# Two attention layers: one unrolled schedule with the norms beside the steps, in place of two looped phases

## The diff under test

The two phases with their loops become one unrolled program: every engine walks one list of 768 units (16 times 16, then 16 times 32) and a table of events by unit, with constants in all waits. The norms of batch 1 to 3 of the first layer, and all norms between the layers, become events of the steps: moments and scaling stay on VectorE, the inverse roots are computed on GpSimd by a power of -0.5 and one Newton step where ScalarE took a square root, the normalising of `acc` goes to ScalarE, and the sum with `x` to GpSimd. The transposed rows go through `x_bank` and are kept for two batches rather than four. Ahead of the first step stand only batch 0's rows; `x` is loaded in four parts, and the first projection weights go ahead of the small tables and the output weights. In the first layer the events of `project` for the keys and the query tiles 0 and 1 of the next step move from units 5, 7 and 9 to 4, 6 and 8, so that users of `x_bank` are two units apart; the split of the key weights comes three units after its projection, as against one. The first step of the second layer is run like any other, so its keys and queries are split by GpSimd alone. The clearing of `acc` goes from GpSimd to VectorE. The expert stage keeps its code, but for the names of its buffers.

```diff
+
+
+OWN = (
+    {0: [("project", 3, 0)], 1: [("split_o", 0, -1)], 2: [("project", T_V, 0)],
+     3: [("split_o", 1, -1), ("values", 2, -1)], 4: [("split_o", 2, -1), ("project", T_K, 1)],
+     6: [("turn_v", 0, 0), ("split_o", 3, -1), ("project", 0, 1)], 7: [("values", 3, -1)], 8: [("project", 1, 1)],
+     10: [("output", 0, -1)], 11: [("values", 0, 0)], 12: [("output", 1, -1)], 14: [("project", 2, 1)],
+     15: [("values", 1, 0)]},
+    {0: [("project", 3, 0)], 2: [("project", T_V, 0)], 3: [("split_o", 0, -1)],
+     5: [("turn_v", 0, 0), ("split_o", 1, -1)], 6: [("split_o", 2, -1)], 7: [("split_o", 3, -1), ("values", 3, -1)],
+     9: [("project", T_K, 1)], 11: [("output", 0, -1)], 14: [("output", 1, -1)],
+     15: [("values", 0, 0)], 17: [("project", 0, 1)], 21: [("project", 1, 1)], 23: [("values", 1, 0)],
+     26: [("project", 2, 1)], 31: [("values", 2, 0)]},
+)
...
+JOIN = {3: [("split_o", 0, -1), ("values", 2, -1)]}
+
+
+NORM_INPUT = (("norm_stats", 0, 8), ("norm_gather", 0, 9), ("norm_scale", 0, 9), ("norm_rows", 1, 8),
+              ("rows", 2, 4, 0), ("rows", 2, 8, 1))
+NORM_MIDDLE = (("add_stats", 0, 3), ("add_gather", 0, 4), ("add_scale", 0, 4), ("add_norm", 0, 6), ("add_rows", 0, 8),
+               ("norm_stats", 1, 1), ("norm_gather", 1, 2), ("norm_scale", 1, 2), ("norm_rows", 1, 6),
+               ("rows", 2, 4, 0), ("rows", 2, 8, 1), ("keep_rows", 2, 11))
+NORM_MIDDLE_B = (("add_stats", 0, 6), ("add_gather", 0, 7), ("add_scale", 0, 7), ("add_norm", 0, 10),
+                 ("add_rows", 0, 16), ("norm_stats", 1, 5), ("norm_gather", 1, 6), ("norm_scale", 1, 6),
+                 ("norm_rows", 1, 12), ("rows", 2, 5, 0), ("rows", 2, 19, 1), ("keep_rows", 2, 23))
+
+
+def schedule():
+
+    found = {}
+    for step in range(STEPS + 1):
+        table = dict(OWN[layer(step)])
+        if step == FIRST:
+            table.update(JOIN)
+        for u, events in table.items():
+            for kind, which, d in events:
+                of = step + d
+                if 0 <= of < STEPS and (step < STEPS or d < 0):
+                    found.setdefault(start_of(step) + u, []).append((kind, which, of))
+    for b in range(B):
+        beside = [(NORM_INPUT, b - 1)] if b else []
+        beside.append((NORM_MIDDLE, B - 1) if b == 0 else (NORM_MIDDLE_B, B + b - 1))
+        for table, window in beside:
+            for kind, g, u, *which in table:
+                found.setdefault(start_of(G * window + g) + u, []).append(
+                    (kind, which[0] if which else 0, (b, window >= B - 1)))
+    return found
+
+
+EVENTS = schedule()
+LAST_SLOT = max(EVENTS) + 2
+FIRST_TILES = (T_K, 0, 1, 2)
+TILE_ORDER = (T_K, 0, 1, 2, 3, T_V)
+
+
+def splits_at(n):
+
+    late = [(which, of + 1) for kind, which, of in EVENTS.get(n - 3, []) if kind == "project" and which == T_K]
+    soon = [(which, of + 1) for kind, which, of in EVENTS.get(n - 1, []) if kind == "project" and which != T_K]
+    return [(which, of) for which, of in late + soon if of < STEPS]
+
+
...
-        phases = [
-            Phase(0, D1, wa_in, oa_in, {
-                0: [("project", 3, 0)], 1: [("split_o", 0, -1)], 2: [("project", T_V, 0)],
-                3: [("split_o", 1, -1)], 4: [("split_o", 2, -1)], 5: [("project", T_K, 1)],
-                6: [("turn_v", 0, 0), ("split_o", 3, -1)], 7: [("project", 0, 1)], 9: [("project", 1, 1)],
-                10: [("output", 0, -1)], 12: [("output", 1, -1)], 14: [("project", 2, 1)]}),
-            Phase(1, D2, wb_in, ob_in, {
-                0: [("project", 3, 0)], 2: [("project", T_V, 0)], 3: [("split_o", 0, -1)],
-                5: [("turn_v", 0, 0), ("split_o", 1, -1)], 6: [("split_o", 2, -1)], 7: [("split_o", 3, -1)],
-                9: [("project", T_K, 1)], 11: [("output", 0, -1)], 14: [("output", 1, -1)],
-                17: [("project", 0, 1)], 21: [("project", 1, 1)], 26: [("project", 2, 1)]}),
-        ]
 
...
-        def steps(eng, slot, ph):
-
-            def step(s, parity, of, upto=ph.units):
-                for u in range(upto):
-                    slot(s, parity, u, of)
-            step(0, 0, (0, 1))
-            with eng.Fori(0, (STEPS - 2) // 2) as pair:
-                step(2 * pair + 1, 1, (-1, 0, 1))
-                step(2 * pair + 2, 0, (-1, 0, 1))
-            step(STEPS - 1, 1, (-1, 0))
-            step(STEPS, 0, (-1,), max(u for u, ev in ph.slots.items() if any(e[2] == -1 for e in ev)) + 1)
...
+            load_w(0)
...
+            for b in range(1, B):
+                sp.dma_start(x[:, tiles_of(b), :], x_v[:, tiles_of(b), :]).then_inc(x_loaded[b], 16)
+            load_wo(0)
+            cleared_rows = slot_rows.rearrange("(p r) h -> p (r h)", p=P)
+            sp.wait_ge(w_ready, PROJ)
+            load_w(1)
+            sp.wait_ge(acc_cleared, 1)
+            for at in CLEARS:
+                n = min(TILES * H, cleared_rows.shape[1] - at)
+                sp.dma_start(cleared_rows[:, at:at + n],
+                             acc[:, :, :].rearrange("p i h -> p (i h)")[:, 0:n]).then_inc(rows_cleared, 16)
+            for step in range(2, STEPS + 1):
+                if step < STEPS:
+                    sp.wait_ge(w_ready, PROJ * step)
+                    load_w(step)
+                if step >= 3:
+                    sp.wait_ge(wo_ready, QTILES * (step - 2))
+                    load_wo(step - 2)
+            sp.wait_ge(wo_ready, QTILES * (STEPS - 1))
+            load_wo(STEPS - 1)
...
+            def inverse_root(out_, of, eps, name):
+
+                sum_, t = newton[:, 0, :], newton[:, 1, :]
+                link(pool.tensor_scalar(sum_, of, eps, None, ALU.add))
+                link(pool.tensor_tensor(out_, sum_, power[:, :], ALU.pow))
+                link(pool.tensor_tensor(t, out_, out_, ALU.mult))
+                link(pool.tensor_tensor(t, t, sum_, ALU.mult))
+                link(pool.tensor_scalar(t, t, -0.5, 1.5, ALU.mult, ALU.add))
+                link(pool.tensor_tensor(out_, out_, t, ALU.mult))
+
+            def minus_mean_times(out_, mean, factor):
+                t = newton[:, 2, :]
+                link(pool.tensor_scalar(t, mean, -1.0, None, ALU.mult))
+                return pool.tensor_tensor(out_, t, factor, ALU.mult)
+
+            def norm_scale(key):
+
+                b, middle = key
+                at = tiles_of(b)
+                mean, var = mv[:, at, 0], mv[:, at, 1]
+                pool.wait_ge(norm_gathered, NORM_NUMBER[key] + 1)
+                inverse_root(inv1[:, at], var, LN_EPS, "first")
+                t = newton[:, 3, :]
+                link(pool.tensor_tensor(t, inv1[:, at], inv1[:, at], ALU.mult))
+                link(pool.tensor_tensor(t, t, var, ALU.mult))
+                inverse_root(scale[:, at], t, RMS_B_EPS if middle else RMS_A_EPS, "second")
+                link(pool.tensor_tensor(scale[:, at], scale[:, at], inv1[:, at], ALU.mult))
+                if middle:
+                    link(minus_mean_times(keep_shift[:, at], mean, inv1[:, at]))
+                minus_mean_times(shift[:, at], mean, scale[:, at]).then_inc(norm_scaled, 1)
+                pool.wait_ge(norm_scaled, NORM_NUMBER[key] + 1)
+
+            pool.wait_ge(consts_ready, 1)
+            pool.tensor_copy(identity_b[:, :], identity[:, :]).then_inc(small_ready, 1)
+            pool.memset(ones[:, :], 1.0).then_inc(small_ready, 1)
+            norm_scale((0, False))
...
+            def turn_rows(k, key):
+                number = X_NUMBER["rows", k, key]
+                pe.wait_ge(rows_ready, NORM_NUMBER[key] + 1)
+                if number:
+                    pe.wait_ge(x_bank_empty, number)
+                for i in range(QT):
+                    mm = pe.transpose(x_bank[:, i * P:(i + 1) * P], htok[:, i, k * P:(k + 1) * P], identity[:, :])
+                mm.then_inc(rows_turned, 1)
...
+            for n in range(LAST_SLOT):
+                if n < ALL_UNITS:
+                    scores(n)
+                if 0 <= n - LAG < ALL_UNITS:
+                    turn(n - LAG)
+                for kind, which, of in EVENTS.get(n, []):
+                    if kind == "project":
+                        project(of, which)
+                    elif kind == "turn_v":
+                        turn_v(of)
+                    elif kind == "values":
+                        values(of, which)
+                    elif kind == "output":
+                        output(of, which)
+                    elif kind == "rows":
+                        turn_rows(which, of)
+
...
+                    elif kind == "rows":
+                        take_rows(which, of)
+                    elif kind == "add_norm":
+                        act.wait_ge(add_scaled, of[0] + 1)
+                        scaled(acc, add_scale, add_shift, acc, of[0], add_normed)
+                    elif kind == "keep_rows":
+                        scaled(acc, inv1, keep_shift, x, of[0], kept)
+                for which, of in splits_at(n):
+                    split_w(of, which)
```

(134 more changed lines are left out.)

1041 lines of the change are left out of this document (462 added, 579 removed).

## What the kernel has to compute

```python
# x: (4, 512, 256).  ln = layer norm over the last axis without weights.
x = x + ln(attn1(ln(x)))      # 16 query heads, 4 key heads, head size 128, rotary positions
x = x + ln(ffn(ln(x)))        # ffn(x): h = x + attn2(rms(x)*ln1_w); return h + moe(rms(h)*ln2_w)
# attn1: h = rms(x)*w; q,k,v = h @ W.T + bias; q,k = rope(q),rope(k)
#        out = softmax(q k^T / sqrt(128) + causal mask) v;  return out @ Wo.T
# attn2: the same without bias and rotary positions: 32 query heads, 8 key heads, head size 64
# moe:   8 experts, the best 2 of each row, relu(x w1) * (x w3) @ w2
```

## The kernel as it stood

| what | value |
|---|---|
| time, median of 3 | 2177.22 us (2170.84 to 2177.76) |
| the profiled execution, its own time | 2172.82 us |
| its span in the profile | 2171.1 us |
| mean granted TensorE clock | 0.944 of full speed |
| busy: TensorE matmul (PE), weight load (PEld) | 1852.4 us (85%), 1478.9 us (68%) |
| busy: VectorE (DVE), ScalarE (ACT), GpSimd (POOL) | 1619.4 us (75%), 1301.9 us (60%), 1139.8 us (53%) |

### Its profile

The page is one execution under the profiler, slowest core; times in us unless marked ns, Lnnn a source line. Parts: engine busy times, 40 slices in busy tenths (PEclk is TensorE's granted clock), DMA queues, the critical chain, the costliest instruction groups (busy, mean ns, idle before and its releaser), DMA issues.

```text
span 2171.1 us, 42557 instructions
## 1 busy us (share of the span) xinstructions
PE 1852.4 (85%) x12142; PEld 1478.9 (68%) x12142; DVE 1619.4 (75%) x3742; ACT 1301.9 (60%) x3721; POOL 1139.8 (53%) x1115
## 2 busy tenths in 40 slices
PE   4899989989999379999999999999950999999980
PEld 3676667667666256767767777777640999999980
DVE  6878888887886687877878777878641677777756
ACT  3655655655565357777777777777711666666750
POOL 4423333433331167776776776777207555655645
PEclk8999999999999789999999999999965999999995
DMA  5100100110010100000011000000005555555523
GB/s 199 40 25 24 48 24 24 36 37 24 24 48 11 39 15 26 26 26 25 25 31 43 25 25 25 25 26 25 11 1 203 182 195 192 193 192 198 202 82 112
DMA packets 83734, 148.27 MB, mean 68 GB/s; under 512 B 4640, under 2 KB 60448, under 8 KB 83232
## 3 DMA queue, kind: packets, MB, share of 16 engines
q1 hardware_dynamic: 80544, 138.71, 18.5%
q0 software_dynamic: 3072, 8.39, 1.2%
HBM read 128.74 MB, written 18.35 MB: 68 GB/s over the span
## 4 chain that ended last, share of the span: by engine, by line
PE 47%; issue 20%; DVE 10%; POOL 10%; ACT 8%; DMA 4%; ACTq 0%; POOLq 0%; SPq 0%; DVEq 0%
PE bank L709 6%; PE bank L684 5%; PE bank L694 5%; PE bank L804 4%; PE bank L806 4%; PE bank L805 4%; DMA w_qkv<-wa_in_dram 3%; POOL w_lo L552 3%; POOL times_cos L505 3%; ACT probs L925 2%; PE bank L653 2%; PE bank L654 2%; PE bank L655 2%; PE bank L723 2%; PE bank L725 2%
## 5 line engine op out<-in xcount | busy, mean ns | idle before, releaser
L925 ACT ACTIVATE probs<-bank,negmax 128x128 f32<-128x128 f32 (+3 forms) x768 | 412.9, 538 | 233.2 <-DVE negmax L1133 221.7
L1145 DVE TENSOR_SCALAR probs<-probs,rinv 128x128 f32<-128x128 f32 (+3 forms) x768 | 490.4, 639 | 0.1
L936 ACT ACTIVATE probsT<-bank 128x128 f32<-128x128 f32 (+3 forms) x768 | 342.9, 447 | 220.8 <-PE bank L694 206.3
L1133 DVE TENSOR_REDUCE negmax<-bank 128x1 f32<-128x128 f32 (+3 forms) x768 | 364.3, 475 | 141.6 <-PE bank L686 139.5
L694 PE MATMUL bank<-identity,probs 128*128 128x128 f32 x1920 | 342.7, 277 | 43.0 <-ACT probsT L936 32.9
L505 POOL TENSOR_TENSOR times_cos<-projected,cosT 128x512 f32<-128x512 f32 x80 | 113.1, 1414 | 338.3 <-ACT projected L908 338.2
L694 PEld LDWEIGHTS bank<-identity,probs 128*128 128x128 f32 x1920 | 207.4, 141 | 100.3 <-issue 46.8
L552 POOL TENSOR_TENSOR w_lo<-w_qkv,w_hi 128x256 fp32r<-128x256 f32 x200 | 167.0, 835 | 102.4 <-ACT w_hi L883 84.9
L520 POOL TENSOR_TENSOR q_hl<-projected,ones 64x512 fp32r<-64x512 f32 x126 | 135.5, 1076 | 159.8 <-ACT projected L910 150.6
L804 PE MATMUL bank<-slot_hi,w_hi 128*128 128x256 f32 x736 | 210.9, 287 | 2.0 <-DVE slot_lo L1328 2.0
L805 PE MATMUL bank<-slot_lo,w_hi 128*128 128x256 f32 x736 | 209.2, 284 | 0.0
(11 more groups left out here) (166 smaller groups left out, 4966.3 us busy)
## 6 DMA issues: line engine op xcount, KB each, us to landing
w_even<-w_in_dram SPq DMA_DIRECT2D x36, 1024.0 KB, 7.1
w_odd<-w_in_dram SPq DMA_DIRECT2D x33, 1024.0 KB, 7.0
w_qkv<-wa_in_dram SPq DMA_DIRECT2D x17, 768.0 KB, 4.3
w_qkv<-wb_in_dram SPq DMA_DIRECT2D x17, 768.0 KB, 4.3
w_o<-oa_in_dram SPq DMA_DIRECT2D x16, 512.0 KB, 3.5
w_o<-ob_in_dram SPq DMA_DIRECT2D x16, 512.0 KB, 3.6
slot_tok<-slot_rows SPq DMA_DIRECT2D x23, 256.0 KB, 9.5
slot_results<-result SPq DMA_DIRECT2D x23, 256.0 KB, 2.2
```

Of the source, the lines that this page charges most:

```text
L925: act.activation(probs[:, i, 0:w], score_bank[u % N_SCORE][:, 0:w], ACT.Exp, bias=negmax[:, i:i + 1], accum_out=rowsum[:, i:i + 1])\
L936: act.activation(probsT[:, j % 2, i, 0:q + 1, q * P:(q + 1) * P], turn_bank[u % N_TURN][:, 0:(q + 1) * P].rearrange("p (k n) -> p k n", n= ...
L1133: dve.tensor_reduce(negmax[:, i:i + 1], score_bank[u % N_SCORE][:, 0:(Q_ORDER[u % QT] + 1) * P], AX_X, ALU.max, negate=True).then_inc(c["m ...
L1145: dve.tensor_scalar(probs[:, i, 0:w], probs[:, i, 0:w], rinv[:, i:i + 1], None, ALU.mult)\
```

## On the chip

The edit cost 0.87% of the run time.

The kernel with the change takes 2191.69 us (median of 4, 2190.33 to 2193.05), the kernel before, in the same runs, 2174.03 us. The ratio is 1.0087 with a 95% interval of 1.0071 to 1.0102: the change made the kernel slower.

A forecast was written before the change was run, and what follows sets the result against it. TensorE was taken to bound both layers (95% busy in the second), so only its standstills could go: 48 + 10 + 20 - 15 = 63 us, and a little more for the undrained pipeline, gave 2108 us, range 2070 to 2142.

The forecast's parts named there:

- The pause between the layers: Start of the second layer, 720 to 800 us: spreading its norms and matmuls over the steps gives back 48 us.
- The start: Kernel's start: a quarter of the tile scaling and piece splitting left, 8 us, plus about 2 from smaller `x` load: 10 us.
- The two-unit spacing in the shared bank: First layer: output product's waits for a projection's bank, about 36 us; two units between them give 20 us back.
- The added rows: Transposed rows through the projections' bank, four first-layer steps, twice each: some 15 us lost, second layer's added waits roughly included.
- The reasoning behind the sum: Norm work moved into the steps: VectorE's share lies beside TensorE, since VectorE is busy 222.05 of 280 us there.
- The strongest way to a slower kernel: GpSimd's power and Newton chain, crowded bank and unrolled code delivery hold each of 32 steps 3 us: 96 us; slower: 0.05.

## Afterwards

### Why the prediction was wrong

The forecast was 2108 us, 69 us faster; the kernel became 17.7 us slower (2191.69 against 2174.03 us).

**Main cause.** The norm work that was put beside the steps, and one reordering in the first layer's steps (the key projection one unit earlier, and with it the key's rotation ahead of a row maximum), cost more than the removed pauses gave. By the traces the saved stretches are worth 82 us (8.5 us at the start, 73.7 us between the layers). With the norms beside the steps left out, the kernel took 2135.43 us, 56 us less; with, in addition, ScalarE's copy of the turned values put ahead of the exponential of the same unit, 2091.63 us, another 44 us less. The two together are 100 us. Against the kernel before, about 29 of the 44 us are what the reordered steps cost and 15 us a gain: the first fifteen steps took 625.3 us before, 654.7 us with the norms left out and 610.0 us with both edits. With the norms in place, the copy's new place alone gave only 8 us (2183.48 us).

**The pause between the layers** (forecast: 48 us back). Right in kind and too small: the stretch from the first layer's last step to the second layer's first maximum fell from 112.1 to 38.4 us. About 10 us of that return in the second layer's first step, which took 42.8 us before and 53.2 us after, and which now also carries the end of the first layer.

**The start** (forecast: 10 us back). 8.5 us came back, although a clearing of 3.47 us moved ahead of the norms on VectorE.

**The two-unit spacing in the shared bank** (forecast: 20 of the output product's 36 us of waits back, by moving the next step's projections one unit earlier). This step failed. The output product's wait for a projection went, but the key projection, one unit earlier, brought its rotation ahead of a row maximum on VectorE; the exponential and, behind it, the copy of the turned values came late, and TensorE's next product, which writes the bank that the copy empties, waited 2.16 us in an ordinary step, after which TensorE ran at its lower clock level: the product's eight matmuls took 3.96 us, 2.32 us at full speed. With the projections put back to their old units the kernel took 2188.13 us (2184.83 to 2191.65), nearly the same, with 31.6 us of output waits in 600, nearly the 33.1 us of the kernel before. So neither place is better by itself; with the new one it was the copy's place behind the exponential that made it dear. Nor did the forecast 20 us lie in the bank: with the copy first and the norms left out, the output product still waited 26.0 us in 600, now for the low part of the last product by the values on VectorE. Of the 15 us by which these fifteen steps were shorter than before, 11 us are TensorE's busy time (571.7 to 560.9 us), that is clock, and 4 us are idle time.

**The added rows** (forecast: 15 us for the crowded bank, and nothing for the rest of the norm work). This is the term that was mis-sized most: all norm events together cost 56 us. Even by its own figure, up to 2.4 us a wait, the fourteen turns of rows (eight in the first layer, six in the second) come to up to 34 us. A single order on VectorE makes 24 us of it: with the rows' low part taken ahead of the rotation of the same unit, and nothing else changed, the kernel took 2167.69 us, and the four steps with rows fell from 52 or 53 us to 46.4 us; 13.5 of the 24.6 us there are matmuls that ran at full clock again. With the chain of inverse roots on GpSimd (7.9 us for 19 small operations) and the row scaling behind it moved to later units, and nothing else changed, the kernel took 2182.1 us, 10 us less; in the second layer its wait only moved to other work of the step. How the rest of the 56 us divides between waits and the clock was not separated.

**The reasoning behind the sum** failed where it said that VectorE's work "lies beside TensorE" because VectorE is busy for 222 of 280 us. In the first fifteen steps after the change VectorE is busy for 510 of 690 us, 74%, a lower share than the 83% before, and yet TensorE stood still for 93 us in place of 53 us. A share of busy time tells that there is room; it does not tell whether the room is in front of the operation that the next engine needs. VectorE, ScalarE and GpSimd took their lists in order here, so a piece of 2 to 8 us delays all that stands behind it. The Trainium skill says of the queues (TensorE: Matmul & The Clock Gate, "Architectural detail: the array is 16× 32×32, not 1× 128×128") that those of ScalarE and VectorE are strictly first in, first out; the trace agrees: the scores of a unit were ready at 226.99 us, and their maximum began at 230.41 us, behind the rotation.

**What the sum left out** is the clock. In the first fifteen steps the mean granted clock fell from 0.98 to 0.95, and some 20 us of the 65 us that these steps lost are matmuls that took longer for it (TensorE's busy time grew from 571.7 to 597.2 us, some 5 us of that for the rows). For the steps the forecast counted waits alone.

**The strongest way to a slower kernel** (about 2205 us) was named in part: the bank and the chain of roots did hold up steps. It put 96 us on all 32 steps alike and counted the delivery of unrolled code, for which no run shows a cost: without norms and with the copy first, the unrolled steps of the first layer take 41.0 us, where the looped ones took 42.2 us in the mean. Those of the second layer take 50.3 us against 49.7 us; a longer wait for VectorE's probabilities (15.2 against 7.6 us in 750) is about as large as that difference.

### What to carry to other kernels

When serial work is moved beside a pipelined loop, do not ask whether an engine has room, but what stands right behind the inserted piece in that engine's list, and follow it to the engine that bounds: empty a shared PSUM bank before any longer piece of the same unit, and put the copy that frees the bounding engine's next bank ahead of work that waits for a third engine. A wait that is taken away should be followed to the next wait in the same step before its time is counted, and a stall of about 2 us on TensorE can cost nearly as much again in clock (here 1.64 us in the product behind a stall of 2.16 us).

### What the runs showed of the hardware

- The granted clock fell to its lower level for one short stretch in six of the nine ordinary steps between the second and the thirteenth of the kernel after. A stall of 2.16 us stood in all six, but also in two of the other three. Before the change a stall of about 2.36 us stood in every step, and in nine of fourteen no fall came with it; without norms and with the copy first, a stall of 1.9 us stood in every step, and no fall came at all. Which stalls are followed by one was not settled.
- On GpSimd an operation on 128x4 elements takes about 0.20 us and the power 1.04 to 1.42 us; with the gaps between linked operations, the 19 operations of one norm between the layers make 7.9 us.
- VectorE's half product of the rotation (64x512, two operands) takes 0.68 to 0.69 us in all 42 cases of the kernel after in which no GpSimd operation overlaps it. Beside GpSimd's product it depends on which of the two comes first. Where VectorE's began 0.06 us after the product, it took 1.80 us; where it began 0.11 us ahead, it kept its 0.69 us, and the product took 1.71 us in place of 1.3. From the timeline of the kernel after:

```profile
217.35 1.31 POOL L575 TENSOR_TENSOR times_cos<-projected,cosT 128x512 f32<-128x512 f32 x1 [3.94 <-ACT projected L935]
217.41 1.80 DVE L1117 TENSOR_TENSOR times_sin<-projected,sinT 64x512 f32<-64x512 f32 x1
...
232.99 0.69 DVE L1117 TENSOR_TENSOR times_sin<-projected,sinT 64x512 f32<-64x512 f32 x1 [0.93 <-ACT projected L935]
233.10 1.71 POOL L575 TENSOR_TENSOR times_cos<-projected,cosT 128x512 f32<-128x512 f32 x1 [3.95 <-ACT projected L935]
```

The Trainium skill (SBUF — State Buffer, "Who interferes with whom") says that a VectorE instruction with two SBUF inputs contends with a GpSimd instruction that reads SBUF; the trace agrees with these four rows, and no run here separated it.
